# Four gathered and four dense tiles in place of five and three, with all gathered rows summed on VectorE

### Which function is being tuned?

```python
h = tok(x)                            # 1024 tokens x 256, in 8 tiles of 128 tokens
h = layernorm(h + attn(h))            # attn itself adds its input: 2h + softmax(...)V
# feed-forward part, for each token:
sim = einsum('btphn,hkpn->pbthk', q, keys)          # 4 heads, 128 keys, 2 halves
sx, ix = top_k(sim[0], 8); sy, iy = top_k(sim[1], 8)
scores, pos = top_k(all 64 sums sx + sy, 8)         # 8 of 64 pairs, for each head
indices = (ix * 128 + iy)[pos]                      # clipped to the 4096 rows
ew = silu(einsum('btd,bthkd->bthk', h, down_embed[indices])) * softmax(scores)
experts = einsum('bthk,bthkd->btd', ew, up_embed[indices])
mlp = (silu(h @ w_gate.T) * (h @ w_up.T)) @ w_down.T
h = layernorm(h + mlp + experts)
```

### Which lines change?

Tile 4 becomes dense, so S is four tiles wide and 128 gathers are left of 160. The diagonal products and the matrices for them go; VectorE adds the rows of all gathered tiles, beginning with its own h1 and no longer with the MLP's sum, which is added at the final statistics. The ring of slots has 22 in place of 29, the ring of table pairs 4 in place of 5, and every engine's order is written anew (only parts are shown).

```diff
-FIRST, DENSE = 1, 3
+FIRST, DENSE = 1, 4
-GATHER = [0, 4, 5, 6, 7]
+GATHER = [0, 5, 6, 7]
-BY_PE = 2 * HEADS
-BY_DVE = GATHER[BY_PE // HEADS:]
-RING = 5
+RING = 4
-SLOTS = 29
+SLOTS = 22
-FINISH = [0, 4, 5, 6, 7, 3, 1, 2]
+FINISH = [0, 5, 6, 7, 1, 2, 3, 4]
-CHOOSE = [0, 1, 4, 2, 3, 5, 6, 7]
+CHOOSE = [0, 1, 2, 5, 3, 4, 6, 7]
...
             def load_pair(p):
-                elif p == 2:
+                elif p == 1:
                     sp.wait_ge(region_done, 2 * STEPS)
...
             def gathers(first, last):
-                    if SLOTS <= i < TOPK * BY_PE + SLOTS:
-                        pool.wait_ge(diag_used, i - SLOTS + 1)
-                    elif i >= TOPK * BY_PE + SLOTS:
-                        pool.wait_ge(added, i - SLOTS - TOPK * BY_PE + 1)
+                    if i >= SLOTS:
+                        pool.wait_ge(added, i - SLOTS + 1)
...
-            def add_rows(n):
-                    pe.matmul(acc(t), diag[:, j % 4, :], row(n, j)[:, D:2 * D],
-                              start=(h == 0 and j == 0), stop=False, skip_group_check=True).then_inc(diag_used, 1)
...
-            def diagonals(n):
-                    act.activation(diag[:, j % 4, :], ident, ACT.Copy, scale=weight[:, n % 2, j:j + 1]
-                                   ).then_inc(diag_ready, 1)
...
             def add_rows(n):
                 t, h = GATHER[n // HEADS], n % HEADS
                 dve.wait_ge(weight_ready, n + 1)
-                if h == 0:
-                    dve.wait_ge(acc_done[t], 1)
                 for j in range(TOPK):
-                    before = row_sum[:, j % 2, :]
-                    if h == 0 and j < 2:
-                        before = h1[:, t, :] if j == 0 else acc(t)
-                    elif n > BY_PE or j >= 2:
-                        dve.wait_ge(added, TOPK * (n - BY_PE) + j - 1)
-                    dve.scalar_tensor_tensor(row_sum[:, j % 2, :], row(n, j)[:, D:2 * D],
-                                             weight[:, n % 2, j:j + 1], before, ALU.mult, ALU.add).then_inc(added, 1)
+                    up, share, total = row(n, j)[:, D:2 * D], weight[:, n % 2, j:j + 1], row_sum[:, j % 2, :]
+                    if h == 0 and j == 1:
+                        dve.tensor_scalar(total, up, share, None, ALU.mult).then_inc(added, 1)
+                        continue
+                    if h > 0 or j >= 2:
+                        dve.wait_ge(added, TOPK * n + j - 1)
+                    dve.scalar_tensor_tensor(total, up, share, h1[:, t, :] if h == 0 and j == 0 else total,
+                                             ALU.mult, ALU.add).then_inc(added, 1)
...
+            def sum_rows(g):
+                dve.wait_ge(added, TOPK * HEADS * (g + 1))
+                step(dve.tensor_tensor(h1[:, GATHER[g], :], row_sum[:, 0, :], row_sum[:, 1, :], ALU.add))
...
+            hidden_product(5)
+            pack_dense(3)
+            hidden_product(6)
+            add_rows(0)
+            hidden_product(7)
+            onehots(0)
+            onehots(1)
             row_dots(2)
-            chosen_rows(4, 0)
-            top_keys(2, 0)
-            first_statistics(7)
-            weigh(1)
+            soften(1, 2)
+            onehots(2)
+            onehots(3)
+            add_rows(1)
+            onehots(4)
             weigh(2)
-            key_indices(2, 0)
-            hidden_product(0)
+            onehots(5)
+            add_rows(2)
+            onehots(6)
+            onehots(7)
             row_dots(3)
-            top_pairs(2, 0)
-            pair_indices(2, 0)
-            first_norm(7)
-            chosen_rows(2, 0)
-            hidden_product(1)
             row_dots(4)
-            hidden_product(2)
-            top_keys(3, 0)
-            key_indices(3, 0)
-            top_pairs(3, 0)
-            hidden_product(3)
             weigh(3)
-            soften(1, 2)
+            add_rows(3)
+            weigh(4)
+            sum_rows(0)
+            add_rows(4)
+            apply_gates(0)
```

More of the change, by code:

```diff
@@ L99, in pair @@
             slot = p % RING
-            return pairs_low[:, slot] if slot < 2 else pairs_high[:, slot - 2]
+            return pairs_low[:, slot] if slot < 1 else pairs_high[:, slot - 1]
+        row_sum = sb("row_sum", [P, 2, D], F32)
+        dense_soft = sb("dense_soft", [P, DENSE, PICKS], F32)
+        selT = sb("selT", [P, DENSE, 4, PICKS], F16)
+        selW = sb("selW", [P, DENSE, 2, 2, PICKS], F16)
         querywT = sb("querywT", [P, DK, D], F32)
@@ L338, in _ @@
             gathers(4, 6)
-            first_rstd(2)
+            first_rstd(3)
             gathers(6, 8)
+            first_rstd(4)
+            first_rstd(5)
             gathers(8, 10)
-            first_rstd(3)
             gathers(10, 12)
@@ L517, in hidden_up @@
                 hidden(i, upwT, up_bank, up_done)
-            def add_rows(n):
[L520 to L524, removed]
-                    pe.matmul(acc(t), diag[:, j % 4, :], row(n, j)[:, D:2 * D],
-                              start=(h == 0 and j == 0), stop=False, skip_group_check=True).then_inc(diag_used, 1)
             def add_mlp(t):
                 pe.wait_ge(m_ready, MK * (1 + t // (TILES // 2)))
-                if t == 4 and t in BY_DVE:
-                    pe.wait_ge(h1T_ready, TILES)
[L532 to L542, removed]
+                if t == GATHER[0] or t == FIRST:
+                    pe.wait_ge(gates_ready, 4 * STEPS)
+                elif t in GATHER:
+                    pe.wait_ge(var2_ready, GATHER.index(t))
+                elif t == FIRST + 2:
+                    pe.wait_ge(h1T_ready, TILES)
                 for q in range(MK):
-                    last = pe.matmul(acc(t), mT[:, q, t * P:(t + 1) * P], downwT[:, q, :], start=(opens and q == 0),
-                                     stop=(t in GATHER and q == MK - 1), skip_group_check=True)
+                    last = pe.matmul(acc(t), mT[:, q, t * P:(t + 1) * P], downwT[:, q, :],
+                                     start=(t != LAST - 1 and q == 0), stop=(t in GATHER and q == MK - 1),
+                                     skip_group_check=True)
                 if t in GATHER:
@@ L592, in _ @@
             embed(1, 0)
+            embed(1, 1)
             keys_of(0)
             keys_of(1)
+            embed(1, 2)
+            embed(1, 3)
             scores(0)
+            scores(1)
             values_of(0)
-            scores(1)
-            embed(1, 1)
+            embed(1, 4)
             turn_probs(0)
+            turn_probs(1)
+            embed(1, 5)
+            attend(0)
             values_of(1)
[L601 to L605, removed]
+            keys_of(2)
+            keys_of(3)
             turn_h1(0)
-            embed(1, 5)
+            scores(2)
+            scores(3)
             query(0)
@@ L610, in _ @@
             similarities(0)
+            embed(2, 0)
             values_of(2)
[L612 to L616, removed]
             turn_h1(1)
-            embed(2, 0)
+            turn_probs(2)
+            turn_probs(3)
             embed(2, 1)
             embed(2, 2)
+            attend(2)
             embed(2, 3)
             embed(2, 4)
-            turn_probs(2)
             embed(2, 5)
-            attend(2)
+            values_of(3)
             query(1)
-            embed(3, 0)
+            keys_of(4)
+            turn_h1(2)
+            keys_of(5)
             similarities(1)
             values_of(4)
[L630 to L633, removed]
             scores(4)
@@ L641, in _ @@
             embed(3, 5)
+            turn_probs(4)
             turn_h1(3)
-            turn_probs(4)
+            values_of(5)
+            attend(4)
             turn_probs(5)
-            values_of(5)
+            query(2)
+            similarities(2)
+            turn_h1(4)
+            attend(5)
             keys_of(6)
-            attend(4)
             keys_of(7)
@@ L650, in _ @@
             scores(7)
-            turn_h1(4)
-            query(4)
[L653 to L659, removed]
-            values_of(7)
[L661 to L666, removed]
+            turn_h1(5)
+            values_of(6)
+            query(5)
+            similarities(5)
+            query(3)
+            turn_probs(6)
+            attend(6)
+            turn_probs(7)
+            hidden_gate(0)
+            similarities(3)
+            query(4)
+            values_of(7)
             turn_h1(6)
-            query(5)
             attend(7)
@@ L684, in _ @@
             hidden_up(4)
-            add_rows(3)
+            similarities(4)
+            query(6)
+            similarities(6)
+            query(7)
+            similarities(7)
             hidden_gate(5)
@@ L702, in _ @@
             build(5)
-            add_mlp(4)
-            add_mlp(5)
+            build(6)
+            build(7)
+            add_mlp(3)
+            add_mlp(0)
             chunk_dots(0)
@@ L708, in _ @@
             chunk_dots(3)
-            query(7)
+            chunk_dots(4)
+            chunk_dots(5)
```

(274 more changed lines are left out.)

200 lines of the change are left out of this document (42 added, 158 removed).

### Where does the old version spend its time?

The page is one execution under the profiler, slowest core; times in us unless marked ns, Lnnn a source line. Parts: engine busy times, 40 slices in busy tenths (PEclk is TensorE's granted clock), DMA queues, the critical chain, the costliest instruction groups (busy, mean ns, idle before and its releaser), DMA issues.

```text
span 305.4 us, 4486 instructions
## 1 busy us (share of the span) xinstructions
PE 260.2 (85%) x1384; PEld 196.9 (64%) x1384; DVE 236.3 (77%) x1006; ACT 102.5 (34%) x240; POOL 183.2 (60%) x183
## 2 busy tenths in 40 slices
PE   5599999899989999989999998998967878294990
PEld 4398979677574456668999685775644654172680
DVE  0013989999998979999997699799794664799682
ACT  1022233476384356963556203110114101111100
POOL 3001177787778777378878788777778777430020
PEclk9889999999999999998555899999979799789796
DMA  6990069888877788879856999999999999995001
GB/s 178 307 398 6 0 173 173 171 187 196 193 186 185 188 191 197 173 207 224 188 175 174 347 193 174 232 245 268 283 230 225 227 208 266 232 204 164 20 17 52
DMA packets 20166, 58.43 MB, mean 191 GB/s; under 512 B 3504, under 2 KB 6192, under 8 KB 20144
## 3 DMA queue, kind: packets, MB, share of 16 engines
q0 software_dynamic: 12800, 41.95, 61.9%
q1 hardware_dynamic: 7344, 16.21, 15.5%
HBM read 57.10 MB, written 1.05 MB: 190 GB/s over the span
## 4 chain that ended last, share of the span: by engine, by line
DVE 25%; PE 23%; DMA 22%; POOL 17%; issue 7%; SPq 2%; ACT 1%; POOLq 0%; DVEq 0%; ACTq 0%
DMA rows<-in_table,row_index 17%; POOL rows L319 16%; DVE rows L1127 7%; DVE row_sum L1148 5%; PE keys_bank L563 4%; DMA pairs_low<-in_table_pairs 3%; PE mixed_bank L563 3%; PE keys_bank L495 2%; DVE top_val L1040 2%; PE mixed_bank L404 2%; PE side_bank L525 2%; DMA xT<-in_x_t 2%; DVE top_idx L1046 2%; DVE S L1183 1%; PE last_bank L563 1%
## 5 line engine op out<-in xcount | busy, mean ns | idle before, releaser
L319 POOL DMA_INDIRECT rows<-in_table,row_index x160 | 171.1, 1069 | 62.8 <-issue 35.7
L1127 DVE CUSTOM_DVE_ANT_0 rows<-rows,h 128x256 f32<-128x256 f32 x160 | 56.8, 419 | 21.2 <-DMA rows<-in_table,row_index 21.1
L848 ACT ACTIVATE silu_S<-keys_bank 128x384 f32<-128x384 f32 x32 | 15.4, 490 | 67.7 <-PE keys_bank L495 48.7
L1148 DVE SCALAR_TENSOR_TENSOR row_sum<-rows,weight,row_sum 128x256 f32<-128x256 f32 x90 | 36.5, 476 | 0.0
L495 PE MATMUL keys_bank<-h1T,pairs_high 128*128 128x384 f32 x72 | 27.3, 522 | 7.5 <-ACT silu_S L848 7.5
L495 PE MATMUL keys_bank<-h1T,pairs_low 128*128 128x384 f32 x56 | 21.3, 527 | 7.7 <-DMA pairs_low<-in_table_pairs 4.5
L825 ACT ACTIVATE diag<-consts,weight 128x128 f32<-128x128 f32 x64 | 23.4, 397 | 9.6 <-DVE weight L1134 5.9
L495 PEld LDWEIGHTS keys_bank<-h1T,pairs_high 128*128 128x128 f32 x72 | 14.6, 205 | 17.0 <-issue 10.2
L404 PE MATMUL mixed_bank<-xT,tokwT 128*128 128x256 f32 x72 | 18.0, 396 | 4.3 <-DMA xT<-in_x_t 3.7
L495 PEld LDWEIGHTS keys_bank<-h1T,pairs_low 128*128 128x128 f32 x56 | 11.2, 202 | 15.6 <-DMA pairs_low<-in_table_pairs 5.1
L331 POOL TENSOR_TENSOR small<-small,minus_half 128x1 f32<-128x1 f32 x8 | 4.7, 589 | 26.6 <-DVE small L1197 26.5
(11 more groups left out here) (139 smaller groups left out, 535.3 us busy)
## 6 DMA issues: line engine op xcount, KB each, us to landing
pairs_high<-in_table_pairs SPq DMA_DIRECT2D x9, 512.0 KB, 9.7
pairs_low<-in_table_pairs SPq DMA_DIRECT2D x7, 512.0 KB, 9.6
rows<-in_table,row_index POOLq DMA_INDIRECT x160, 6.6
xT<-in_x_t SPq DMA_DIRECT2D x6, 384.0 KB, 7.1
out_h<-h SPq DMA_DIRECT2D x8, 128.0 KB, 1.8
tokwT<-in_tok_wT SPq DMA_DIRECT2D x6, 128.0 KB, 2.5
xT<-in_x_t SPq DMA_DIRECT2D x6, 128.0 KB, 2.8
attnwT<-in_attn_wT SPq DMA_DIRECT2D x2, 256.0 KB, 4.6
```

The source lines that it names most:

```text
L319: pool.indirect_dma_start(out=rows[:, i % SLOTS, :], out_offset=None, in_=table, in_offset=bass.IndirectOffsetOnAxis(ap=row_index[:, g, h ...
L848: act.activation(silu_S[:, c % SILU_RING, :], dots_bank[c % 2][:, 0:WIDTH], ACT.Silu).then_inc(silu_S_ready, 1)
L1127: last = dve.tensor_tensor_reduce(down, down, h1[:, t, :], 1.0, 0.0, ALU.mult, ALU.add, dots[:, n % 2, j:j + 1])
L1148: dve.scalar_tensor_tensor(row_sum[:, j % 2, :], row(n, j)[:, D:2 * D], weight[:, n % 2, j:j + 1], before, ALU.mult, ALU.add).then_inc(add ...
```

### What were the times without the change?

| | before |
|---|---|
| median of 2 runs | 306.2 us (303.41 to 308.99) |
| the profiled execution | 307.23 us, its span 305.4 us |
| PE busy | 260.2 us, 85% |
| DVE busy | 236.3 us, 77% |
| ACT busy | 102.5 us, 34% |
| POOL busy | 183.2 us, 60% |
| DMA | 58.43 MB, mean 191 GB/s |

### Did it help?

The edit cost 5.8% of the run time.

The changed kernel takes 322.86 us (322.03 to 323.68, two runs) against 306.2 us before; the ratio is 1.0585, its 95% interval 1.0318 to 1.0851. In a second series, on one chip beside the experiments, it took 326.05 us (321.96 to 329.2, four runs) against 305.69 us. Two of those four (328.96 and 329.2 us) are slow executions, with a lower granted clock, and the changed kernel stands at some 322.5 us without them.

What follows compares the result with a forecast made beforehand. It took TensorE rather than the DMA as the limit: builds ending at 155 us, 133 us of TensorE work and 7.5 us idle at the end make 295.5, plus stalls of 5 to 6: 301 us, range 289 to 312.

Steps and rivals of the forecast that it cites:

- That the builds start near 120 and end near 155 us: One-hot builds: start some 19 us earlier, near 120 us; eight builds instead of six end near 155 us instead of 165.
- eight dots at a mean of 0.419 us: VectorE ahead of the builds: eight dots are 3.4 us, so moving six groups of dots behind them takes away 20 us.
- That TensorE has 133 us of work behind the builds: TensorE behind the builds: wider products and 32 more table products, less moved products, raise busy time from 109.4 to 133 us.
- That VectorE gets 17 us more there: VectorE behind the builds: a fourth dense width, one more selection and two more statistics add about 17 us.
- That taking away 32 of 160 gathers relieves the DMA, so that stalls fall from 23 us to 5 or 6: Row gathers: 32 fewer save about 38 us of DMA time, so DMA stops limiting and stalls fall from 23 to 5–6 us.
- gathers halt after 22 until the first adds near 118 us: Row gathers ahead of the builds: 22 slots freed only by VectorE halt them, eating much of the DMA saving; no size given.
- The strongest way to the other side: Last eleven groups: short ring makes VectorE wait for rows, stalls stay 20 us or more, 314 us; slower by over 2%: 0.19.

### Why was the prediction wrong?

I forecast 301 us (289 to 312), and faster was the likeliest outcome; it is 322.86 us and slower.

**The main cause is the ring of slots for gathered rows, cut from 29 to 22.** The changed kernel with 29 slots took 312.44 us, 1.0195 times the kernel before (1.0082 to 1.0307), against 322.86 us with 22. Its work and order were kept; only the four blocks of the MLP's hidden values shared one place to make room. That is about 10 of the 17 us by which the change made the kernel slower. The kernel before, with nothing changed but 29 slots to 22, went from 305.78 to 341.61 us. The wider dense tiles are not the main cause: with half of the gathers left out and all dense work done, the changed kernel took 297.66 us. Nor is the shorter ring of table pairs: TensorE waits 3.3 us for pairs behind the builds, where it waited 4.5 us before.

**That the builds start near 120 and end near 155 us:** right but for 3 us. The first large one-hot starts at 122.5 us, and the builds end at 158.3 us. One term was misread: eight dots at a mean of 0.419 us are not 3.4 us, because their times overlap; busy time gives 2.8 us (5.69 us for two groups), so the six groups taken out of the stretch ahead of the builds were 17 us of VectorE, not 20.

**That TensorE has 133 us of work behind the builds:** close. It is 135.6 us, from 158.3 us to the end of the span at 321.9 us. But this term is not independent of the waits, as it was taken at the granted clock of the kernel before, which waits too. With half of the gathers left out, the same 438 matrix records took 123.5 us. The three stretches behind the builds, changed kernel, half of the gathers, kernel before:

```profile
158.30:321.90 163.60, 135.58 (x438) 88.40 (x434) 126.90 (x481) 28.57 (x54) 104.76 (x98) 0.91 0.82 202
...
156.40:291.00 134.60, 123.50 (x438) 82.28 (x434) 124.79 (x469) 28.70 (x54) 44.99 (x40) 0.97 0.45 132
...
165.00:305.40 140.40, 109.36 (x393) 78.28 (x392) 106.79 (x407) 25.11 (x55) 82.82 (x81) 0.90 0.82 198
```

The mean granted clock, where 1 is the 2.4 GHz level, is 0.97 without the row waits and 0.91 with them. Of the 29.0 us between the first two stretches, 16.9 are TensorE's idle time and 12.1 its slower work, so in these two traces waiting for rows costs more than the gaps themselves.

**That VectorE gets 17 us more there:** it got 20.1 us (126.9 against 106.8). Dots and adds were 6.5 of them, and the forecast had no term for those.

**That taking away 32 of 160 gathers relieves the DMA, so that stalls fall from 23 us to 5 or 6: this is the step that failed.** I took a fifth off the whole stream and did not ask where in time it came off. Before, 88 gathers had been issued when the builds ended and 72 were left. After, 39 had been issued and 89 are left. The DMA share ahead of the builds went from 0.82 to 0.31, and behind them, over 159 to 300 us, it is 0.94. Nor was DMA relief the right remedy: with rows of half the length the share fell to 0.77, and VectorE still waited 25.8 us for rows instead of 32.5. I had written that gathers halt after 22 until the first adds near 118 us, which is what happens (25.5 us idle, ended at 119.2 us), but gave it no number. The new order of VectorE would have given it: 22 gathers, and eight more for each group of adds that it places ahead of the end of the builds. There are three such groups, so at most 46 of 128. The other seven had their slots by 148 us, but GpSimd was held by gathers of up to 8.41 us beside the one-hots, which the forecast did not have at all; the chain of waits runs through the longest of them to the first missing rows.

**The sum of the miss.** The span is 321.9 us against 301. The builds ended 3.3 us later, TensorE's work was 2.6 us more, and its idle time behind the builds was 28.0 us (163.6 less 135.6) instead of 13. That last term, in which the stalls of 5 to 6 us stand, is 15 of the 21 us. Before the change the same idle time was 31.0 us (140.4 less 109.4): it hardly fell.

**The strongest way to the other side,** that VectorE waits for rows at its last eleven groups for want of slots and the kernel takes 314 us, named the right mechanism and stopped 9 us short. VectorE waits seven times, 32.5 us in all, the first time 11.8 us across the end of the builds.

How far the backlog goes with the time behind the builds can be read across the traces of the kernels with four dense tiles. "Left" is the number of gathers not issued when the builds ended:

| kernel | builds end | left | from there to the end of the span |
|---|---|---|---|
| changed | 158.3 us | 89 | 163.6 us |
| changed, with 32-bit one-hots (execution of 326.97 us) | 160.5 us | 88 | 164.6 us |
| changed, with rows of half the length | 158.9 us | 89 | 156.8 us |
| first two groups of adds moved ahead | 164.9 us | 84 | 158.4 us |
| 29 slots (execution of 316.13 us) | 162.0 us | 80 | 152.3 us |
| tile 0 by diagonal products | 178.0 us | 74 | 151.2 us |

Against the changed kernel, 5, 9 and 15 gathers fewer go with 5.2, 11.3 and 12.4 us less, 0.8 to 1.3 us each, and GpSimd's spacing is 1.26 us. These kernels differ in more than the backlog (the one with 29 slots also has them behind the builds), so this is a reading and no experiment. Fewer left helps only if it is not paid for ahead of that point. Moving the adds of two groups forward freed slots sooner and the builds ended 6.6 us later, and the kernel took 325.11 us, no less than the changed one.

What stays open: the 2% by which the changed kernel with 29 slots is still slower than the kernel before. It has a longer row of gathers behind the builds than before (80 against 72), and no run brought that to 72 without other losses. Also open is the cost of the gathers that last 6.3 and 8.4 us during the one-hots. They stay with 29 slots (6.30 and 5.47 us) and with one-hots of 32-bit elements (6.30 and 5.46 us), and no run removed them.

### What carries over to other kernels?

When a change takes work from a stream that is limited in one stage, count what is left for that stage and not the total: here 32 gathers fewer in all were 17 more in the stretch where VectorE waited for rows. The number of buffers is a term of the sum like any duration. Seven slots of 29 were worth 36 us to one order of work and about 10 us to another, and a change that pays for wider tiles with them has to be priced with them. Freeing buffers sooner did not help here, where the same order let the builds end 6.6 us later. And a wait costs TensorE more than its gap where the granted clock falls with it: the same 438 records took 135.6 us at 0.91 and 123.5 us at 0.97.

### What did the runs show of the hardware that was not expected?

Single gathers of GpSimd lasted 6.30 and 8.41 us, where the median is 0.957 us, when VectorE ran its one-hot operations of 1.2 us back to back. The kernel before has up to 3.35 us in the same stage. The gather that started at 122.32 us ended at 128.62 us, 1.2 us after the two one-hot steps did (127.45 us), and the one of 8.41 us ended 1.2 us after an unbroken run of adds and one-hots (152.94 us). With 1,024 32-bit elements in place of 2,048 16-bit ones, at the same 1.2 us, the first was again 6.30 us. One-hots are not needed for it: a gather of 5.19 us, from 209.78 us, stood beside sixteen adds and two gate operations in a row, and again ended 1.2 us after them (213.80 us). Runs of eight adds of 0.48 us, which also read two operands from SBUF, had gathers of 0.95 to 1.3 us beside them. So what goes with the long gathers is a long unbroken run of such operations; the kernel before has index searches and other work between most of its one-hot steps. That is read from these traces, and no run varied it.

The Trainium skill, page "SBUF — State Buffer", section "Who interferes with whom", has VectorE and GpSimd share a port pair under an exclusive lock, and says that a VectorE instruction with two SBUF inputs contends with a GpSimd instruction that reads SBUF. These traces fit that such an operation can hold a gather back. The same section infers that an element-wise operation of two tensors takes only the read interface and leaves the making of descriptors alone; the gathers of 6 and 8 us beside exactly such operations speak against that for indirect gathers. No run here tells which port they waited for.
